# Small tables move into the first chunk of a load, two transposes move between two products, a norm moves ahead of index arithmetic, and an up-projection is cut 12, 2, 2

## The chip, the cores and the metric

One Trainium2 chip, all 8 cores. Every core runs the same program on its own two batches of the sixteen; nothing is exchanged between cores. The time is microseconds on the device of the slowest core, as the median of several runs.

## What is computed

A gated cross-attention layer and then a sparse feed-forward layer with product keys, all in float32. Per core: 2 batches (`b` is 0 or 1), 128 tokens, width 256.

```python
x = x + tanh(g_xattn) * xattn(layernorm(x), ctx, Wq, Wk, Wv, Wsk, Wsv, Wo)
x = x + tanh(g_ffn)   * ffn(layernorm(x), Wq, keys, e_down, e_up)

# xattn: q = concat[ctx, xn] @ Wq (32 heads of 8), keys and values from xn and from ctx (8 heads, shared by 4),
#        alibi bias, causal windows of 64 (ctx) and 32 (xn), softmax over both, @ Wo
# ffn:   sim1, sim2 = q1 . keys1, q2 . keys2  (4 heads, 128 keys each)
#        s1, i1 = top_k(sim1, 8); s2, i2 = top_k(sim2, 8)
#        final_scores, pk = top_k(s1[:, None] + s2[None, :], 8); index = i1 * 128 + i2 (clipped to 2048 rows)
#        hidden = silu(x . e_down[index]) * relu(final_scores)
#        out = sum over picks of hidden * e_up[index]
```

The kernel doesn't gather rows of e_down and e_up. It computes all 2048 hidden values of a token, multiplies them with a matrix of coefficients that is zero but at the picked rows, and multiplies by the whole of e_up.

## The kernel before

Each engine has its own instruction stream, written out by hand in one order; semaphores join the streams. Nothing is scheduled by a program, so the order of work is the order of the calls.

**Loads.** One queue (SyncE) issues all loads in order. `first` holds, per partition, what the attention's start needs: `load` at L291 brings it in two transfers, 256 KB that raise `chunk_loaded` (half 0 of the transposed context and of Wq) and 454 KB that raise `first_loaded` (half 1 of both, the key weights `wk_sb`, and the small tables: the identity `ident` for transposes, `ranks`, and `own_rows`). `second` (the other half of Wq, value weights, gates), `cb` (masks) and `wo` follow once x has landed.

**Start on TensorE.** `keep_warm(13)` issues 13 matmuls on constants that nobody reads. `ctx_project_q` then forms the context's share of the queries: for each of two halves `k`, two products of 128x256, which the profile shows as two rows each. `transpose_xn(b)` turns the normalised x of batch `b` (two transposes, two products of `xn` with `ident`), ScalarE copies the result to `xn_t`, and `ctx_project_k`, `project_q`, `project_k` and so on follow. Projections of x wait for `xn_t_ready`, `second_loaded` and `wk_spread` (VectorE's spread of the key weights, which waits for `first_loaded`). `max_scores(0)` is the first to need `cb`.

**Middle, on VectorE.** After attention of batch 1 VectorE adds the residual (L537), takes the statistics of the second norm (L463 to L465), and GpSimd computes the reciprocal root (`norm`, L331). `ffn_norm(1)` applies it (L468) and raises `xn2_ready`, for which TensorE's `transpose_xn2(1)` (L914) waits. Among these stand the steps that turn batch 0's picks into one-hot matrices: `top_match`, `top_names`, `top_places` (sums of the named indices, then their places, L609 to L622), `first_hots`, `one_hots`. The last two raise `hots_ready`.

**End, on TensorE.** `hidden(b, c)` (L955) computes the hidden values of quarter `c`, `coefficients(b, half)` (96 small matmuls of the one-hot matrices) the coefficients; VectorE's `activations(b)` multiplies the two in place (L648 for the first half, L653 for the second, raising `act_ready` twice). `up_project(b, groups)` (L986) is the last product, 16 groups `a` of 128 rows of e_up, each one matmul in the code and two rows in the profile. Batch 0's is cut in three, with `coefficients(1, 0)` and `coefficients(1, 1)` between. After it come `up_project(1)`, the residual (L659) and the store.

Of the kernel before, what the change touches and what calls it, by code (L numbers as in the profile page):

```python
# [18 lines left out]
KC = HID // 128  # L19
# [6 lines left out]
NH, NKV, D = 32, 8, 8  # L26
# [3 lines left out]
NC, NG4 = 2, 4  # L30
# [33 lines left out]
C_ALL = C_REP + NJ  # L64

F_CHUNK = B * T + HID
F_WK = KC * F_CHUNK
F_SMALL = F_WK + 2 * KC * NKV * D  # L70
F_ALL = F_SMALL + C_ALL
S_WQ = 0
S_WV = S_WQ + KC * HID
S_GATES = S_WV + 2 * KC * NKV * D
# [13 lines left out]
def program(nc, x, first, second, wo, fwq, keys_t, down_t, up, c_bf, c_iota, out):  # L88
    st = ExitStack()
    with st:  # L90
        def sb(name, shape, dt=F32):
            return st.enter_context(nc.sbuf_tensor(name, shape, dt))
# [4 lines left out]
        def sem(name):  # L97
            return st.enter_context(nc.semaphore(name))
# [3 lines left out]

        first_sb = sb("first_sb", [128, F_ALL])
        second_sb = sb("second_sb", [128, S_ALL])
        chunks = first_sb[:, 0:F_WK].rearrange("p (k w) -> p k w", w=F_CHUNK)
        ctx_sb = chunks[:, :, 0:B * T].rearrange("p k (b t) -> p b k t", t=T)
        wq_sb = [chunks[:, :, B * T:F_CHUNK], second_sb[:, S_WQ:S_WV].rearrange("p (k n) -> p k n", n=HID)]
        wk_sb = first_sb[:, F_WK:F_SMALL].rearrange("p (k n) -> p k n", n=NKV * D)
        wv_sb = second_sb[:, S_WV:S_GATES].rearrange("p (k n) -> p k n", n=NKV * D)
        small = first_sb[:, F_SMALL:F_ALL]  # L110
        gates = second_sb[:, S_GATES:S_ALL]
        wk_rep = sb("wk_rep", [128, 2 * KC, NKV, NJ, D])
        wo_sb = sb("wo_sb", [128, 2, HID])
# [74 lines left out]
        q_ps = [b0_ps[:, 0, 0:256], b0_ps[:, 1, 0:256]]  # L188
# [17 lines left out]
        chunk_loaded = sem("chunk_loaded")  # L206
        first_loaded = sem("first_loaded")
# [80 lines left out]
        @block.sync  # L288
        def _(sp):
            def load(dst, src, s):  # L290
                sp.dma_start(dst, src).then_inc(s, 16)  # L291

            load(x_all[:, :, :], x[:, :, :], x_loaded)
            load(first_sb[:, 0:F_CHUNK], first[:, 0:F_CHUNK], chunk_loaded)
            load(first_sb[:, F_CHUNK:F_ALL], first[:, F_CHUNK:F_ALL], first_loaded)

            sp.wait_ge(x_loaded, 16)
            load(second_sb[:, :], second[:, :], second_loaded)
            load(cb[:, :], c_bf[:, :], cb_loaded)
            load(wo_sb[:, :, :], wo[:, :, :], wo_loaded)  # L300

            sp.wait_ge(wo_loaded, 16)
            load(iotas[:, :], c_iota[:, :], iota_loaded)
            load(keys_sb[:, :, :], keys_t[:, :, :], keys_loaded)
            sp.wait_ge(keys_loaded, 16)
            for k in range(KC):
                load(fwq_sb[:, k, :], fwq[128 * k:128 * k + 128, :], fwq_loaded)
                sp.wait_ge(fwq_loaded, 16 * (k + 1))
            for i in range(PARTS):
                es = slice(E // PARTS * i, E // PARTS * (i + 1))  # L310
                load(down_sb[:, :, es], down_t.rearrange("(k p) n -> p k n", p=128)[:, :, es], down_loaded)
                sp.wait_ge(down_loaded, 16 * (i + 1))
            for i in range(PARTS):
                a = slice(NI1 // PARTS * i, NI1 // PARTS * (i + 1))
                load(up_sb[:, a, :], up.rearrange("(a p) n -> p a n", p=128)[:, a], up_loaded)
                sp.wait_ge(up_loaded, 16 * (i + 1))
            for b in range(B):
                sp.wait_ge(y_ready, b + 1)
                sp.dma_start(out[b, :, :], x_in[b][:, :]).then_inc(out_stored, 16)
            sp.wait_ge(out_stored, 16 * B)  # L320
# [127 lines left out]
        def _(dve):  # L448
# [3 lines left out]
            def mark(ins):  # L452

                steps["n"] += 1
                ins.then_inc(dve_step, 1)
                return steps["n"]
# [30 lines left out]
            def spread_q(s):  # L487
                b, c = divmod(s, NC)
                dve.wait_ge(q_projected, s + 1)
                if s == 0:  # L490
                    dve.wait_ge(first_loaded, 16)
                q = q_ps[c][:, 128 * b:128 * b + 128].rearrange("p (n q) -> p n q", n=NBLK)
                v.tensor_tensor(q_own[:, b, c], q.unsqueeze(2).broadcast_to([128, NBLK, NJ, QB]),  # L493
                                own_rows.unsqueeze(1).unsqueeze(3).broadcast_to([128, NBLK, NJ, QB]), ALU.mult).then_inc(q_ready, 1)
# [49 lines left out]
            def ffn_norm(b):  # L544
                dve.wait_ge(rstd2_ready, b + 1)
                norm_apply(x_in[b], mv2[b], rstd2[b], xn2[b], xn2_ready)
# [56 lines left out]
                rest = mark(v.tensor_tensor(w_rest[:, :], picks_t[:, 2, :], w_parts[b][:, 0, :], ALU.subtract))  # L603
                return val, rest

            def top_places(b, val, rest):

                dve.wait_ge(dve_step, val)
                named = mark(v.tensor_reduce(pick_i[:, :, :].rearrange("p a n -> p (a n)"), val_r[:, :, :], AX_X, ALU.add))  # L609
                dve.wait_ge(dve_step, rest)  # L610
                second = mark(v.tensor_copy(w_parts[b][:, 1, :], w_rest[:, :]))

                dve.wait_ge(dve_step, named)
                above = mark(v.tensor_scalar(beyond[:, :], pick_i[:, 0, :], float(NI1), float(NK - 1), ALU.is_ge, ALU.mult))
                v.tensor_scalar(picks[:, 0, :], pick_i[:, 0, :], float(NI1 - 1), None, ALU.min)
                dve.wait_ge(dve_step, above)
                placed = mark(v.tensor_tensor(picks[:, 1, :], pick_i[:, 1, :], beyond[:, :], ALU.max))
                dve.wait_ge(dve_step, second)
                v.tensor_tensor(w_parts[b][:, 2, :], w_rest[:, :], w_parts[b][:, 1, :], ALU.subtract)
                dve.wait_ge(dve_step, placed)  # L620
                link(v.transpose(picks_t[:, 0:2, :].rearrange("p a g -> p (a g)"), picks[:, 0:2, :].rearrange("p a n -> p (a n)")))
                link(v.tensor_copy(ib[:, :, :], picks_t[:, 0:2, :]))  # L622
# [3 lines left out]
            def first_hots(b):  # L626
                if b == 0:
                    dve.wait_ge(iota_loaded, 16)
                for half, qs in enumerate(halves):
                    v.tensor_tensor(hot1[b][:, qs], numbers(iota1, 2 * NI1), paired(ib[:, 0, :], half, 2 * NI1),  # L630
                                    ALU.is_equal).then_inc(hot1_made, 1)
# [65 lines left out]
            names = top_names(0, *matched)  # L697
            att_residual(1)
            ffn_stats(1)
            top_places(0, *names)  # L700
            ffn_norm(1)
            first_hots(0)
            one_hots(0)
            best = top_halves(1)
# [1 line left out]
            ranks_of = top_best(*pairs)  # L706
            activations(0)
            names = top_names(1, *top_match(1, *ranks_of))
            top_places(1, *names)
            first_hots(1)  # L710
            one_hots(1)
            activations(1)
# [4 lines left out]
        def _(pe):  # L717
            src = [ctx_sb, xn_t]

            def mm(out, lhs, rhs, start, stop):  # L720

                return nc.tensor.matmul(out, lhs, rhs, start=start, stop=stop, skip_group_check=True)  # L722

            def ctx_project_q():
                for k in range(KC):
                    pe.wait_ge(first_loaded if k else chunk_loaded, 16)
                    for c in range(NC):
                        mm(q_ps[c], wq_sb[0][:, k, 128 * c:128 * c + 128], ctx_sb[:, :, k, :], start=(k == 0), stop=False)

            def ctx_project_k():  # L730
                pe.wait_ge(wk_spread, 1)
                for c in range(NC):
                    to = k_ps[c].rearrange("p (b n a t) -> p a b n t", b=B, a=NSRC, t=QB)[:, 0]
                    for k in range(KC):
                        mm(to, wk_rep[:, k, NG4 * c:NG4 * c + NG4].rearrange("p h j d -> p (h j d)"),
                           ctx_sb[:, :, k, :].rearrange("p b (n t) -> p b n t", t=QB), start=(k == 0), stop=(k == KC - 1))
# [47 lines left out]
                    nc.tensor.matmul(to, one.broadcast_to([128, 128]), one.broadcast_to([128, 512]), start=True, stop=True)  # L784

            def transpose_xn(b):
                if b == 0:
                    pe.wait_ge(first_loaded, 16)
                pe.wait_ge(xn_ready, b + 1)
                for k in range(KC):  # L790
                    last = nc.tensor.transpose(xn_ps[b][:, k * T:(k + 1) * T], xn[b][:, k * 128:(k + 1) * 128], ident)
                last.then_inc(xn_transposed, 1)
# [195 lines left out]
                    last.then_inc(up_done, 1)  # L988

            keep_warm(13)  # L990
            ctx_project_q()
            transpose_xn(0)
            transpose_xn(1)
            ctx_project_k()
            project_q(0)
            project_k(0)
# [59 lines left out]
            hidden(1, 3)  # L1056
            up_project(0, range(12))
            coefficients(1, 0)
            up_project(0, range(12, 15))
            coefficients(1, 1)  # L1060
            up_project(0, range(15, 16))
            up_project(1)


# [108 lines left out]
```

## Time and profile before

| | |
|---|---|
| median of 3 runs | 96.62 us (96.57 to 96.68) |
| the profiled execution's own time | 96.45 us |
| its span, first to last instruction, slowest core (core 6) | 94.6 us |
| spans of the 8 cores | 93.3 to 94.6 us |
| TensorE busy (matmul) | 86.2 us, 91% of the span |
| VectorE, ScalarE, GpSimd busy | 60.1, 27.2, 6.8 us |
| chain that ended last | TensorE 72%, VectorE 13%, transfers 7% of the span |

The span runs from the first to the last instruction of a core; 1.85 us of the execution's time lie around it. Every row shown below is of the slowest core unless it says otherwise, and its times count from the start of that core's span.

### The profile page before, as it was taken

How to read it: one execution, taken by the hardware profiler on the slowest of the kernel's cores; microseconds unless marked ns; L12 is line 12 of the kernel's file. 1: busy time of each engine (PE TensorE's matmuls, PEld its weight loads, DVE VectorE, ACT ScalarE, POOL GpSimd, SP SyncE). 2: the span in 40 equal slices, each digit the busy share in tenths (PEclk: the TensorE clock that was granted, in tenths of full speed). 3: DMA queues.
4: the chain of work that ended last, by engine and by line, in shares of the span. 5: the costliest groups of instructions: out<-in, count | busy, mean ns of one | idle time of the engine just before them, and what ended most of it. 6: DMA issues, size and time to landing. Idle time of an engine off the chain costs nothing.

```text
span 94.6 us, 3498 instructions; the slowest of 8 cores (93.3 to 94.6 us)
## 1 busy us (share of the span) xinstructions
PE 86.2 (91%) x1561; PEld 72.7 (77%) x1561; DVE 60.1 (64%) x210; ACT 27.2 (29%) x50; POOL 6.8 (7%) x20
## 2 busy tenths in 40 slices
PE   6997999896799999898999996999999999979980
PEld 2355989685699777797889895999989988858860
DVE  4553085919109745296996799989958999652011
ACT  6200210603473209334638423363022200000000
POOL 7350030110000000100000020000000000000000
PEclk9999999999999999999999999999999999999999
DMA  1979423320332133331343223343220000001001
GB/s 23 251 175 337 187 55 98 111 89 29 118 108 71 50 118 114 106 82 54 104 111 108 52 68 111 111 111 86 62 91 0 0 0 0 7 7 55 0 0 55
DMA packets 6094, 7.84 MB, mean 83 GB/s; under 512 B 448, under 2 KB 4928, under 8 KB 6080
## 3 DMA queue, kind: packets, MB, share of 16 engines
q1 hardware_dynamic: 6080, 7.63, 27.5%
q8 instruction: 12, 0.20, 1.1%
q14 instruction: 2, 0.02, 0.1%
HBM read 7.36 MB, written 0.26 MB: 81 GB/s over the span
## 4 chain that ended last, share of the span: by engine, by line
PE 72%; DVE 13%; DMA 7%; issue 2%; ACT 2%; SPq 1%; POOL 1%
PE b_ps L722 30%; PE b_ps L986 15%; PE b_ps L955 13%; DMA first_sb<-first 7%; PE b_ps L923 4%; DVE m_neg L501 3%; PE b_ps L937 2%; PE b_ps L908 2%; PE b_ps L893 2%; PE b_ps L899 1%; DVE m_neg L500 1%; DVE x_all L537 1%; DVE stats L463 1%; PE b_ps L914 1%; DVE m_neg L499 1%
## 5 line engine op out<-in xcount | busy, mean ns | idle before, releaser
L955 PE MATMUL b_ps<-xn_t,down_sb 128*128 128x128 f32 x128 | 16.9, 280 | 0.0
L955 PEld LDWEIGHTS b_ps<-xn_t,down_sb 128*128 128x128 f32 x128 | 15.3, 191 | 0.5 <-issue 0.2
L986 PE MATMUL b_ps<-up_sb,hs 128*128 128x256 f32 x64 | 14.8, 383 | 0.3 <-DVE hs L653 0.3
L986 PEld LDWEIGHTS b_ps<-up_sb,hs 128*128 128x128 f32 x64 | 11.8, 190 | 2.2 <-issue 0.7
L377 ACT ACTIVATE probs<-b_ps 128x1024 f32<-128x1024 f32 x8 | 7.8, 1021 | 10.6 <-PE b_ps L722 10.6
L410 ACT ACTIVATE hs<-b_ps 128x512 f32<-128x512 f32 x8 | 4.8, 598 | 9.9 <-PE b_ps L955 9.9
L499 DVE TENSOR_REDUCE m_neg<-b_ps 128x4 f32<-128x256 f32 x4 | 1.7, 427 | 8.5 <-PE b_ps L722 8.5
L722 PEld LDWEIGHTS b_ps<-k_rep,q_own 32*128 32x128 f32 x192 | 6.1, 186 | 0.7 <-issue 0.2
L784 PE MATMUL b_ps<-const-bfloat16-1.0 128*128 128x512 bf16 x13 | 5.7, 630 | 0.8 <-PEq L1160 0.8
L722 PE MATMUL b_ps<-q_own,k_rep 32*128 32x128 f32 x128 | 5.5, 285 | 0.6 <-DVE m_rows L512 0.6
L722 PE MATMUL b_ps<-k_rep,q_own 32*128 32x128 f32 (+2 forms) x192 | 6.0, 265 | 0.0
L501 DVE TENSOR_REDUCE m_neg<-b_ps 128x8 f32<-128x1280 f32 x4 | 5.9, 1481 | 0.0
L722 PEld LDWEIGHTS b_ps<-q_own,k_rep 32*128 32x128 f32 x128 | 4.3, 186 | 1.2 <-DVE m_rows L512 0.9
L659 DVE SCALAR_TENSOR_TENSOR x_all<-b_ps,second_sb,x_all 128x256 f32<-128x256 f32 x2 | 1.0, 479 | 6.3 <-PE b_ps L986 6.3
L331 POOL TENSOR_TENSOR rstd<-var_eps,half_neg 128x1 f32<-128x1 f32 x4 | 2.2, 550 | 37.5 <-DVE var_eps L465 37.4
L653 DVE TENSOR_TENSOR hs<-b_ps,hs 128x256 f32<-128x256 f32 x8 | 2.8, 417 | 3.2 <-PE b_ps L722 3.2
L493 DVE TENSOR_TENSOR q_own<-b_ps,first_sb 128x512 f32<-128x512 f32 x4 | 2.7, 690 | 3.1 <-PE b_ps L722 3.1
L784 PEld LDWEIGHTS b_ps<-const-bfloat16-1.0 128*128 128x128 bf16 x13 | 1.8, 145 | 3.8 <-issue 3.8
L722 PE MATMUL b_ps<-cb 32*128 32x512 bf16 (+2 forms) x64 | 4.0, 323 | 0.6 <-ACT k_rep L359 0.6
L722 PE MATMUL b_ps<-probs,v_near 128*32 128x128 f32 x128 | 4.3, 275 | 0.0
L563 DVE FIND_INDEX8 top_i<-top_s,sims 128x8 uint32<-128x128 f32 x16 | 4.3, 284 | 0.0
L923 PE MATMUL b_ps<-xn_t,fwq_sb 128*128 128x128 f32 x32 | 4.1, 281 | 0.0
(109 smaller groups left out, 142.3 us busy)
## 6 DMA issues: line engine op xcount, KB each, us to landing
down_sb<-down_t SPq DMA_DIRECT2D x8, 256.0 KB, 2.8
up_sb<-up SPq DMA_DIRECT2D x8, 256.0 KB, 2.9
cb<-c_bf SPq DMA_DIRECT2D x1, 640.0 KB, 7.9
fwq_sb<-fwq SPq DMA_DIRECT2D x2, 256.0 KB, 3.1
first_sb<-first SPq DMA_DIRECT2D x1, 454.0 KB, 6.4
second_sb<-second SPq DMA_DIRECT2D x1, 385.0 KB, 6.4
x_all<-x SPq DMA_DIRECT2D x1, 256.0 KB, 2.7
first_sb<-first SPq DMA_DIRECT2D x1, 256.0 KB, 3.1
```

The costliest lines, as they stand in the source:

```text
L377: nc.scalar.activation(probs[b][:, kv:kv + 2, :], score_ps[s][:, 2 * pair:2 * pair + 2, :], ACT.Exp).then_inc(exp_done, 1)
L410: nc.scalar.activation(hs[b][:, 4 * c:4 * c + 4, :].rearrange("p a t -> p (a t)"), h_ps[c], ACT.Silu).then_inc(hs_ready, 1)
L493: v.tensor_tensor(q_own[:, b, c], q.unsqueeze(2).broadcast_to([128, NBLK, NJ, QB]), own_rows.unsqueeze(1).unsqueeze(3).broadcast_to([128, ...
L499: v.tensor_reduce(m_neg[s][:, :, 0], src[:, :, 0:KB], AX_X, ALU.max, negate=True)
L501: link(v.tensor_reduce(m_neg[s][:, :, 2:4], src[:, :, 192:512].rearrange("p g (n k) -> p g n k", n=2), AX_X, ALU.max, negate=True))
L563: last = v.max_index(top_i[:, half, h], top_s[b][:, half, h], sims[b][:, half, h])
L653: last = v.tensor_tensor(h, coef_of[:, 1, pair, 8 * c:8 * c + 8], h, ALU.mult)
L722: return nc.tensor.matmul(out, lhs, rhs, start=start, stop=stop, skip_group_check=True)
L784: nc.tensor.matmul(to, one.broadcast_to([128, 128]), one.broadcast_to([128, 512]), start=True, stop=True)
L923: last = nc.tensor.matmul(fq_ps[b][h // 2][:, h % 2 * T:(h % 2 + 1) * T], fwq_sb[:, k, h * 128:(h + 1) * 128], xn2_t[b][:, k, :], start=(k ...
L955: last = nc.tensor.matmul(h_ps[c][:, i * T:(i + 1) * T], down_sb[:, k, a * NK:(a + 1) * NK], xn2_t[b][:, k, :], start=(k == 0), stop=(k == ...
L986: last = nc.tensor.matmul(up_ps[b][:, 0:HID], hs[b][:, a, :], up_sb[:, a, :], start=(a == 0), stop=(a == NI1 - 1))
```

## The change

Four edits, none of which adds or removes an engine instruction.

1. `first` is packed in another order: the small tables stand behind half 0. The first transfer carries them too (652 instead of 512 floats per partition, 326 KB), the second 768 instead of 908 (384 KB). `spread_q(0)`, which needs `own_rows`, waits for `chunk_loaded`.
2. `ctx_project_q` takes the half `k` as an argument. Half 0, then both transposes of xn, then half 1. The transposes no longer wait for `first_loaded`.
3. `top_places` is split: `top_sums` (the sum and the second weight part) stays where it was, `ffn_norm(1)` follows, and the rest of `top_places(0)` comes behind it.
4. `up_project(0)` is cut 12, 2, 2 groups instead of 12, 3, 1.

```diff
+F_STEP = F_CHUNK + C_ALL
+F_WK = F_STEP + F_CHUNK
+F_ALL = F_WK + 2 * KC * NKV * D
...
-            load(first_sb[:, 0:F_CHUNK], first[:, 0:F_CHUNK], chunk_loaded)
-            load(first_sb[:, F_CHUNK:F_ALL], first[:, F_CHUNK:F_ALL], first_loaded)
+            load(first_sb[:, 0:F_STEP], first[:, 0:F_STEP], chunk_loaded)
+            load(first_sb[:, F_STEP:F_ALL], first[:, F_STEP:F_ALL], first_loaded)
...
                 if s == 0:
-                    dve.wait_ge(first_loaded, 16)
+                    dve.wait_ge(chunk_loaded, 16)
...
-            def top_places(b, val, rest):
+            def top_sums(b, val, rest):
 
                 dve.wait_ge(dve_step, val)
                 named = mark(v.tensor_reduce(pick_i[:, :, :].rearrange("p a n -> p (a n)"), val_r[:, :, :], AX_X, ALU.add))
                 dve.wait_ge(dve_step, rest)
                 second = mark(v.tensor_copy(w_parts[b][:, 1, :], w_rest[:, :]))
+                return named, second
+
+            def top_places(b, named, second):
...
-            top_places(0, *names)
+            summed = top_sums(0, *names)
             ffn_norm(1)
+            top_places(0, *summed)
...
-            def ctx_project_q():
-                for k in range(KC):
-                    pe.wait_ge(first_loaded if k else chunk_loaded, 16)
-                    for c in range(NC):
-                        mm(q_ps[c], wq_sb[0][:, k, 128 * c:128 * c + 128], ctx_sb[:, :, k, :], start=(k == 0), stop=False)
+            def ctx_project_q(k):
+                pe.wait_ge(first_loaded if k else chunk_loaded, 16)
+                for c in range(NC):
+                    mm(q_ps[c], wq_sb[0][:, k, 128 * c:128 * c + 128], ctx_sb[:, :, k, :], start=(k == 0), stop=False)
...
             def transpose_xn(b):
-                if b == 0:
-                    pe.wait_ge(first_loaded, 16)
                 pe.wait_ge(xn_ready, b + 1)
...
-            ctx_project_q()
+            ctx_project_q(0)
             transpose_xn(0)
             transpose_xn(1)
+            ctx_project_q(1)
             ctx_project_k()
...
             up_project(0, range(12))
             coefficients(1, 0)
-            up_project(0, range(12, 15))
+            up_project(0, range(12, 14))
             coefficients(1, 1)
-            up_project(0, range(15, 16))
+            up_project(0, range(14, 16))
             up_project(1)
```

On TensorE the start reads as follows before the change; products from `first_sb` are `ctx_project_q`, those with `xn` the transposes, those with `wk_rep` `ctx_project_k`.

```order
L784 MATMUL b_ps<-const-bfloat16-1.0 128x512 x13
L722 MATMUL b_ps<-first_sb 128x256 [waits chunk_loaded]
L722 MATMUL b_ps<-first_sb 128x256
L722 MATMUL b_ps<-first_sb 128x256 [waits first_loaded]
L722 MATMUL b_ps<-first_sb 128x256
L791 MATMUL b_ps<-first_sb,xn 128x128 [waits xn_ready,first_loaded]
L791 MATMUL b_ps<-first_sb,xn 128x128
L791 MATMUL b_ps<-first_sb,xn 128x128 [waits xn_ready]
L791 MATMUL b_ps<-first_sb,xn 128x128
L722 MATMUL b_ps<-first_sb,wk_rep 128x8x32 [waits wk_spread]
```

The same place on TensorE after it (its helper lines are L727 and L793):

```order
L788 MATMUL b_ps<-const-bfloat16-1.0 128x512 x13
L727 MATMUL b_ps<-first_sb 128x256 [waits chunk_loaded]
L727 MATMUL b_ps<-first_sb 128x256
L793 MATMUL b_ps<-first_sb,xn 128x128 [waits xn_ready]
L793 MATMUL b_ps<-first_sb,xn 128x128
L793 MATMUL b_ps<-first_sb,xn 128x128 [waits xn_ready]
L793 MATMUL b_ps<-first_sb,xn 128x128
L727 MATMUL b_ps<-first_sb 128x256 [waits first_loaded]
L727 MATMUL b_ps<-first_sb 128x256
L727 MATMUL b_ps<-first_sb,wk_rep 128x8x32 [waits wk_spread]
```

The four transposes stand ahead of the first instruction that waits for `first_loaded`.

On VectorE, where the picks of batch 0 meet the second norm of batch 1, before:

```order
L465 TENSOR_SCALAR var_eps_1<-mv_1 128x1 [waits dve_step]
L609 TENSOR_REDUCE pick_i<-val_r 128x64 [waits dve_step]
L611 CAST w_parts<-w_rest 128x32 [waits dve_step]
L614 TENSOR_SCALAR beyond<-pick_i 128x32 [waits dve_step]
L615 TENSOR_SCALAR picks<-pick_i 128x32
L617 TENSOR_TENSOR picks<-pick_i,beyond 128x32 [waits dve_step]
L619 TENSOR_TENSOR w_parts<-w_rest,w_parts 128x32 [waits dve_step]
L621 STREAM_TRANSPOSE picks_t<-picks 128x64 [waits dve_step]
L622 CAST ib<-picks_t 128x64 [waits dve_step]
L468 TENSOR_SCALAR xn_1<-x_all,mv_1,rstd_1 128x256 [waits rstd2_ready,dve_step]
```

And on VectorE after:

```order
L466 TENSOR_SCALAR var_eps_1<-mv_1 128x1 [waits dve_step]
L610 TENSOR_REDUCE pick_i<-val_r 128x64 [waits dve_step]
L612 CAST w_parts<-w_rest 128x32 [waits dve_step]
L469 TENSOR_SCALAR xn_1<-x_all,mv_1,rstd_1 128x256 [waits rstd2_ready]
L618 TENSOR_SCALAR beyond<-pick_i 128x32 [waits dve_step]
L619 TENSOR_SCALAR picks<-pick_i 128x32
L621 TENSOR_TENSOR picks<-pick_i,beyond 128x32 [waits dve_step]
L623 TENSOR_TENSOR w_parts<-w_rest,w_parts 128x32 [waits dve_step]
L625 STREAM_TRANSPOSE picks_t<-picks 128x64 [waits dve_step]
L626 CAST ib<-picks_t 128x64 [waits dve_step]
```

The norm stands ahead of six small instructions instead of behind them.

## Rows read from the trace of the kernel before

**Rows 1.** Span and granted clock of two cores
```profile
core 6: 94.6 us, clock 1.000
core 7: 93.3 us, clock 1.000
```

**Rows 2.** Chain that ended last, 1.6 to 9.7 us: start, length, what
```profile
1.64 6.44 DMA first_sb<-first
...
8.12 1.13 PE b_ps L722 x4
9.25 0.44 PE b_ps L791 x4
```

**Rows 3.** Timeline, 5 to 14 us: start, length, engine, line, what
```profile
5.66 0.58 DVE L468 TENSOR_SCALAR xn<-x_all,mv,rstd 128x256 f32<-128x256 f32 x1 [0.26 <-POOL rstd L331]
...
6.27 1.20 PE L722 MATMUL b_ps<-first_sb 128*128 128x256 f32 x4
8.10 0.90 DVE L484 COPY wk_rep<-first_sb 128x256 f32<-128x256 f32 x4 [1.87 <-DMA first_sb<-first]
...
11.26 0.61 PE L722 MATMUL b_ps<-xn_t,second_sb 128*128 128x128 f32 x4
...
11.71 1.00 POOL L341 COPY m_cols<-cb 128x128 bf16<-128x128 bf16 x4 [5.62 <-DMA cb<-c_bf]
...
13.35 0.61 PE L722 MATMUL b_ps<-cb 32*128 32x512 bf16 x8
```

**Rows 4.** Transfers: KB each, us from issue to landing
```profile
second_sb<-second SPq DMA_DIRECT2D x1, 385.0 KB, 6.4
...
first_sb<-first SPq DMA_DIRECT2D x1, 256.0 KB, 3.1
```

**Rows 5.** Issue of two loads, SyncE's timeline
```profile
1.17 0.90 SPq L291 DMA_DIRECT2D first_sb<-first  x2
3.41 0.33 SPq L291 DMA_DIRECT2D second_sb<-second  x1
```

**Rows 6.** Windows: busy time per engine, granted clock, DMA share, GB/s
```profile
2.40:4.70 2.30, 2.30 (x7) 0.90 (x6) 1.18 (x5) 0.67 (x1) 0.72 (x2) 1.00 1.03 250
```

**Rows 7.** Timeline of core 7, TensorE: the same four products
```profile
6.25 2.01 PE L722 MATMUL b_ps<-first_sb 128*128 128x256 f32 x8
```

**Rows 8.** Timeline, 54 to 58 us, TensorE, GpSimd and VectorE
```profile
54.20 2.84 PE L955 MATMUL b_ps<-xn_t,down_sb 128*128 128x128 f32 x24
...
55.83 0.55 POOL L331 TENSOR_TENSOR rstd<-var_eps,half_neg 128x1 f32<-128x1 f32 x1 [17.53 <-DVE var_eps L465]
...
57.80 0.44 PE L914 MATMUL b_ps<-first_sb,xn 128*128 128x128 f32 x2 [0.76 <-DVE xn L468]
```

**Rows 9.** Chain that ended last, 56.3 to 57.8 us
```profile
56.43 0.13 DVE beyond L614
...
57.33 0.42 DVE xn L468
```

**Rows 10.** Chain that ended last, 80 to 92 us
```profile
82.08 0.80 PE b_ps L722 x55
82.87 0.29 issue
83.16 0.70 PE b_ps L722 x41
...
83.88 0.77 DVE hs L653 x2
...
84.78 7.16 PE b_ps L986 x32
```

**Rows 11.** Timeline of VectorE, 60 to 85 us
```profile
62.94 1.65 DVE L554 MAX8 top_s<-sims 128x8 f32<-128x128 f32 x8 [0.24 <-ACT sims L405]
...
71.27 1.42 DVE L653 TENSOR_TENSOR hs<-b_ps,hs 128x256 f32<-128x256 f32 x4 [1.29 <-PE b_ps L722]
...
79.67 1.09 DVE L284 TENSOR_TENSOR probs<-probs,w_parts 128x512 bf16<-128x512 bf16 x3
```

More of the change, by code:

```diff
@@ L68 @@
 F_CHUNK = B * T + HID
-F_WK = KC * F_CHUNK
-F_SMALL = F_WK + 2 * KC * NKV * D
-F_ALL = F_SMALL + C_ALL
+F_STEP = F_CHUNK + C_ALL
+F_WK = F_STEP + F_CHUNK
+F_ALL = F_WK + 2 * KC * NKV * D
 S_WQ = 0
@@ L104, in program @@
         second_sb = sb("second_sb", [128, S_ALL])
-        chunks = first_sb[:, 0:F_WK].rearrange("p (k w) -> p k w", w=F_CHUNK)
+        chunks = first_sb[:, 0:2 * F_STEP].rearrange("p (k w) -> p k w", w=F_STEP)
         ctx_sb = chunks[:, :, 0:B * T].rearrange("p k (b t) -> p b k t", t=T)
         wq_sb = [chunks[:, :, B * T:F_CHUNK], second_sb[:, S_WQ:S_WV].rearrange("p (k n) -> p k n", n=HID)]
-        wk_sb = first_sb[:, F_WK:F_SMALL].rearrange("p (k n) -> p k n", n=NKV * D)
+        wk_sb = first_sb[:, F_WK:F_ALL].rearrange("p (k n) -> p k n", n=NKV * D)
         wv_sb = second_sb[:, S_WV:S_GATES].rearrange("p (k n) -> p k n", n=NKV * D)
-        small = first_sb[:, F_SMALL:F_ALL]
+        small = first_sb[:, F_CHUNK:F_STEP]
         gates = second_sb[:, S_GATES:S_ALL]
@@ L708, in _ @@
             names = top_names(1, *top_match(1, *ranks_of))
-            top_places(1, *names)
+            top_places(1, *top_sums(1, *names))
             first_hots(1)
@@ L1140 @@
     ctx_t = a(ctx_2048).transpose(0, 2, 1).reshape(BATCHES, KC, 128, T).transpose(2, 0, 1, 3)
-    first = packed(rows(L0_xattn_Wsk), rows(L0_xattn_Wk), consts["c_small"])
+    wk = packed(rows(L0_xattn_Wsk), rows(L0_xattn_Wk))
     def first_of(own):
-        return packed(*[part[:, k] for k in range(KC) for part in (ctx_t[:, own].transpose(0, 2, 1, 3), wq)], first)
+        ctx = ctx_t[:, own].transpose(0, 2, 1, 3)
+        return packed(ctx[:, 0], wq[:, 0], consts["c_small"], ctx[:, 1], wq[:, 1], wk)
     def x_of(own):
```

## The prediction, made before the changed kernel was run

> **What bounds the kernel now.** I read the spans of the cores first. The slowest core has 94.6 us, the quickest 93.3, all at full granted clock [rows 1], so no core is throttled, and what differs between them is waiting. Then I read the chain that ended last, because the change moves waits and removes no work. TensorE is nearly always at work, so time can only come from places where it stands still. Three such places are touched by the change, and the reader should see for each what TensorE waits for and how long.
>
> The first is the start. The chain stands on the second transfer of `first` until 8.08 us. Then come the two products of half 1 (1.13 us) and the transposes of xn (0.44 us), so `ctx_project_k` begins at 9.69 us [rows 2]. The timeline shows that nothing but the order holds the transposes back. The products of half 0 begin at 6.27 us and take 1.20, until 7.47, and VectorE has finished the second xn at 5.66 + 0.58 = 6.24 us [rows 3]. TensorE stands idle for some 0.65 us until the transfer lands.
>
> The second is the norm of batch 1. TensorE finishes quarter 2 of `hidden` at 54.20 + 2.84 = 57.04 us and then idles 0.76 us for `xn`; the reciprocal root that the norm needs had been ready since 55.83 + 0.55 = 56.38 us [rows 8]. Between stand six small VectorE instructions [rows 9].
>
> The third is the end. `coefficients(1, 1)` ends at 83.86 us. VectorE takes 0.77 us from 83.88 for its first two products, and another 0.13 pass before `up_project(1)` starts at 84.78, whereas TensorE has only one group of batch 0 left to fill that [rows 10].
>
> **Edit 1 and 2, the start.** With the transposes moved, TensorE runs them from 7.47 to about 7.91 us, inside its wait. The half 1 products start when the transfer lands, at 8.12, and end at 9.25; then `ctx_project_k` follows at once, since VectorE has spread the first half of the key weights by 8.10 + 0.90 / 2 = 8.55 us [rows 2, 3]. Gain: 9.69 - 9.25 = **0.44 us**.
>
> What can take it away is the first transfer, which becomes longer by 70 KB (72 thousand bytes). It now lands at 1.17 + 3.1 = 4.27 us [rows 4, 5]. At the 250 GB/s that flow then [rows 6], the extra bytes cost 0.29 us, which gives 4.56. The products of half 0 don't begin before 6.27 because the warming matmuls last until then. The slack is 1.7 us, so I cost it at nothing. Without that cover, each microsecond of lateness beyond some 6.5 us would be paid in full.
>
> When does the second transfer land? It has 70 KB less of its own, but stands behind 70 KB more. The loads land in the order of their issue: 4.27 and 8.08 us for the parts of `first`, 3.41 + 6.4 = 9.81 for `second`, 11.7 for `cb` [rows 2 to 5]. The bytes up to the end of `first` are the same, so I keep 8.08. If its own size alone counted, 72 thousand bytes at 250 GB/s would bring it 0.29 us earlier, to 7.8; TensorE, busy with the transposes until 7.91, would use 0.2 of that. So the bounds of this term are 0.44 and 0.64, and I take 0.44. The Trainium skill, page "DMA: Bandwidth & Descriptors", section "Queues, rings and completion order", bears on this: each DMA engine consumes the descriptors of a ring in ring order, and the increment of the semaphore lands only after every earlier write of that engine. The landings above agree with it. By that rule the sum stays at 1.64 us (below), and by the rule of own size it would be 1.84.
>
> Downstream of the start, everything up to 57 us hangs on TensorE or on engines that TensorE releases. TensorE reaches `project_q(0)` at 11.26 - 0.44 = 10.82, after `second` (9.81). It reaches the masks at 13.35 - 0.44 = 12.91, after `cb` (11.7) [rows 3 to 5]. Those are the next waits, with 1.0 and 1.2 us to spare.
>
> The gain is not the same on every core. On core 7 the four products run through in 2.01 us without a wait [rows 7], so there the start gains nothing. But that core is 1.3 us quicker than core 6 [rows 1] and doesn't set the time.
>
> **Edit 3, the norm.** VectorE comes out of the sums at 56.43 [rows 9], and the root is there since 56.38 [rows 8]. Adding a few hundredths for the signal, the norm starts at about 56.43 and ends 0.42 later at 56.85. With 0.05 for the release (57.75 to 57.80 in the old order) [rows 8, 9], TensorE may start at 56.90, which is before it is free (57.04). The idle time of 0.76 us goes entirely: **0.76 us**. The bounds: if the norm had to wait another 0.3 us for the root, TensorE would still idle 0.15 us, and the gain would be 0.6; it can't be more than 0.76. The six instructions and the norm together are the same work, so the one-hot matrices of batch 0 start when they did, 57.75 (before the shift from the start).
>
> Does VectorE become the limit later? Behind the one-hot matrices it waited 0.24 us for batch 1's similarities [rows 11]. These now come 0.76 us earlier relative to it, so VectorE takes 0.24 of that and is then late by 0.52 against TensorE. But it waits 1.29 us for the coefficients at 71.27 [rows 11], which swallows those 0.52. From there both engines run 1.20 us (0.44 + 0.76) ahead of the old times, so nothing of the gain is lost.
>
> **Edit 4, the end.** One group of `up_project` is worth 7.16 / 16 = 0.45 us [rows 10]. `coefficients(1, 1)` starts and ends 0.45 earlier (83.41 in old times), and VectorE's product and the release take it to 83.43 + 0.77 + 0.13 = 84.33. TensorE spends two groups, 0.90 us, from 83.41 to 84.31. So `up_project(1)` starts at 84.33 or so instead of 84.78: **0.44 us**. The new wait in `coefficients(1, 1)` is for the one-hot matrices, ready at 79.67 + 1.09 = 80.76, and TensorE comes at 82.08 - 0.45 = 81.63 [rows 10, 11], 0.9 us after. The bounds: if half of the 0.77 + 0.13 were not covered, 0.2; at most 0.49, when VectorE's wait vanishes.
>
> **The sum.** 0.44 + 0.76 + 0.44 = 1.64 us, the span 94.6 - 1.64 = 92.96. The profiled execution's own time was 96.45, which gives 94.81. The median of the runs is 96.62, 0.17 above it, so I predict 96.62 - 1.64 = 94.98, **95.0 us**.
>
> **The rivals.**
>
> *The second transfer lands earlier.* Its smaller size counts after all: another 0.2 us, 94.8 us. Against it speak the landings in order of issue. Chance 8%.
>
> *The start gains nothing.* Either the first transfer becomes late (beyond about 6.9 us), or the second comes later by 0.4 us, or the slowest core becomes one like core 7, on which nothing waited. 96.62 - 1.20 = 95.4 us. The slack of 1.7 us speaks against the first. Chance 6%.
>
> *The norm or the end gains less than half.* The root is late for the moved norm, or the act of VectorE isn't covered: 95.3 to 95.4 us. For it: the root is there only 0.05 us before it is needed. Against: a lateness of 0.15 is free. Chance 8%.
>
> *A stall of TensorE without a visible releaser moves or grows.* Inside `coefficients(1, 1)` core 6 stood 0.29 us on "issue" [rows 10]. Another one of that size on the slowest core: 95.3 us. One fewer: 94.7. Chance 7%, three quarters of it upward.
>
> *Slower.* The tables chain the transposes, and with them all of the start, to a first transfer that lands very late. If it landed at t, `ctx_project_k` would start at t + 1.20 + 0.44 + 1.13. The other edits win 1.20 us, so this decides from 9.69 + 1.20 = 10.89, that is from t = 8.1 us on; at t = 8.6 the time is 97.1 us. It needs the transfer to be twice as late as in the row, for 27% more bytes. Chance 3%.
>
> *The change doesn't do what it says.* The moved work waits for the same things by another path, and all stays within 0.2% of 96.6. The rows show no other wait of the transposes than the identity and xn. Chance 2%.
>
> **How the numbers follow.** The forecast holds with 66%, between 94.75 and 95.25 us, from the terms' bounds and from spans that vary with the landing. The rivals above are 8, 6, 8, 7, 3 and 2%. A range of 94.6 to 95.5 us takes in the forecast and all rivals but the last two, and leaves out about 1 in 10. Faster by over 0.2% (about what a measurement of this kernel can tell from no change): 95%, same 2%, slower 3%.
>
> **What would show it.** In the changed profile the transposes of xn should stand at about 7.5 us, ahead of the half 1 products, and these should start at the landing near 8.1. TensorE's wait for `xn` before L914's successor should be gone, with the norm directly behind the cast of L611's successor. `up_project(1)` should follow batch 0's last group with almost no idle time. VectorE's wait for the similarities should be gone, and its wait for the coefficients (now 1.29) should be about 0.8 us. The prediction is wrong if the first transfer lands after 6.5 us, if a wait for `second` or `cb` stands where the transposes were, or if the slowest core loses the gain in stalls of its own.

## The result: ratio 0.9869, no gain in the median, and a wait for up_sb in its place

| | before | changed kernel |
|---|---|---|
| ratio to before | 1 | 0.9869 (95% interval 0.9826 to 0.9911) |
| fastest execution | 95.9 us | 94.66 us |
| median of 18 executions | 96.55 us | 96.84 us |
| spans of the profiled execution | 93.3 to 94.6 us | 91.9 to 92.6 us on seven cores, 94.6 on core 2 |

The ratio, like those below, leaves out executions over 1.5% above the quickest of their kernel, which is most of the changed kernel's; but what is slow in these is one to three single cores, on either die (94.3 us or more, with the others below 94 and a granted clock of 0.98 or more on all), so their lateness is told here as the kernel's own. It is why the plain median of all 18 didn't fall, and the profile shows what one such core waits for. The forecast was 95.0 us (94.6 to 95.5). The ratio times 96.55 gives 95.3 us; the six executions behind it took 94.66 to 96.01 us, and in three of them too a core stands at 93.6 us or more.

**The seven cores.** Core 6, the slowest before, now has 92.1 us instead of 94.6. This is the chain that ended last on it, from 50 us on (start, length, what). It answers to [rows 9] and [rows 10].

```profile
53.54 2.68 PE b_ps L957 x24
56.22 0.28 PE b_ps L916 x2
...
72.36 5.18 PE b_ps L988 x24
77.54 1.30 PE b_ps L727 x96
78.84 1.06 PE b_ps L988 x4
79.90 1.47 PE b_ps L727 x96
81.37 8.10 PE b_ps L988 x36
```

VectorE no longer stands between the `hidden` rows and the transposes of the second xn, and the last `up_project` rows run without a wait in front. VectorE's timeline of the middle, same core:

```profile
55.44 0.17 DVE L612 CAST w_parts<-w_rest 128x32 bf16<-128x32 f32 x1
55.59 0.41 DVE L469 TENSOR_SCALAR xn<-x_all,mv,rstd 128x256 f32<-128x256 f32 x1
55.92 0.17 DVE L618 TENSOR_SCALAR beyond<-pick_i 128x32 f32<-128x32 f32 x1
...
69.52 1.42 DVE L657 TENSOR_TENSOR hs<-b_ps,hs 128x256 f32<-128x256 f32 x4 [0.67 <-PE b_ps L727]
```

The norm follows the cast directly, and VectorE's wait for the coefficients has shrunk from 1.29 us [rows 11] to 0.67.

**The start.** Timeline of TensorE on core 2, where the second transfer landed as late as on core 6 before [rows 2, 3]:

```profile
5.82 1.13 PE L727 MATMUL b_ps<-first_sb 128*128 128x256 f32 x4 [0.52 <-DMA first_sb<-first]
...
6.79 0.63 PE L793 MATMUL b_ps<-first_sb,xn 128*128 128x128 f32 x4
...
8.15 1.13 PE L727 MATMUL b_ps<-first_sb 128*128 128x256 f32 x4 [0.73 <-DMA first_sb<-first]
9.12 1.89 PE L727 MATMUL b_ps<-first_sb,wk_rep 128*128 128x256 f32 x8
```

The transposes lie inside the wait. From the half 1 products to `ctx_project_k` there are 9.12 - 8.15 = 0.97 us. In the same view of before, core 6, they were 9.53 - 8.12 = 1.41.

**The core that is late.** Core 2 gained as much up to 72 us and then lost it. TensorE's timeline:

```profile
69.83 2.94 PE L957 MATMUL b_ps<-xn_t,down_sb 128*128 128x128 f32 x24
74.48 5.45 PE L988 MATMUL b_ps<-up_sb,hs 128*128 128x256 f32 x24 [1.70 <-DMA up_sb<-up]
```

`up_project(0)` waits at its start for all eight transfers of `up_sb`. These are issued one at a time, each after the last has landed, behind eight of `down_sb` in the same manner. The chain of core 2 shows how the lateness adds up (length of each transfer of 256 KB):

```profile
48.84 2.71 DMA up_sb<-up
51.57 4.70 DMA up_sb<-up
56.28 2.70 DMA up_sb<-up
...
67.52 4.25 DMA up_sb<-up
71.79 2.64 DMA up_sb<-up
```

Of the sixteen in the whole chain eleven took 2.6 to 3.1 us and the other five 3.4 to 4.7. In the profile of before this wait was already near. On its core 3 the last part was issued at 49.40 + 21.13 - 0.37 = 70.2 us (0.37 is the issue itself) and so landed near 73.0 (2.9 us is the median length there), and TensorE came for it at 73.83:

```profile
49.40 21.13 SPq L291 DMA_DIRECT2D up_sb<-up  x8
```

```profile
73.83 2.43 PE L986 MATMUL b_ps<-up_sb,hs 128*128 128x256 f32 x10
```

So there were 0.8 us to spare where the edits bring TensorE 1.2 us or more forward.

### The profile page after: what moved, and what is told of

It reads as the page before. It is cut to its first block, busy times and chain, and to the rows that moved or that the text cites. A ratio compares the mean times of both kernels' runs of the same rounds, so it can differ in the third digit from the quotient of the medians.

```text
span 94.6 us, 3497 instructions; the slowest of 8 cores (91.9 to 94.6 us)
## 1 busy us (share of the span) xinstructions
PE 85.2 (90%) x1561; PEld 72.3 (76%) x1561; DVE 60.1 (64%) x210; ACT 27.2 (29%) x50; POOL 6.8 (7%) x20
## 4 chain that ended last, share of the span: by engine, by line
DMA 76%; PE 18%; SPq 1%; issue 1%; DVE 1%
DMA down_sb<-down_t 27%; DMA up_sb<-up 27%; PE b_ps L988 15%; DMA wo_sb<-wo 7%; DMA fwq_sb<-fwq 7%; DMA keys_sb<-keys_t 5%; DMA x_all<-x 4%; PE b_ps L727 3%; SPq L292 1%; DVE x_all L663 1%
## 5 line engine op out<-in xcount | busy, mean ns | idle before, releaser
L727 PEld LDWEIGHTS b_ps<-k_rep,q_own 32*128 32x128 f32 x192 | 6.1, 186 | 0.7 <-issue 0.2
L727 PE MATMUL b_ps<-q_own,k_rep 32*128 32x128 f32 x128 | 5.5, 285 | 0.6 <-DVE m_rows L513 0.6
L727 PE MATMUL b_ps<-k_rep,q_own 32*128 32x128 f32 (+2 forms) x192 | 6.0, 265 | 0.0
L727 PEld LDWEIGHTS b_ps<-q_own,k_rep 32*128 32x128 f32 x128 | 4.3, 186 | 1.2 <-DVE m_rows L513 0.9
L788 PE MATMUL b_ps<-const-bfloat16-1.0 128*128 128x512 bf16 x13 | 4.5, 522 | 0.8 <-PEq L1164 0.8
L727 PE MATMUL b_ps<-cb 32*128 32x512 bf16 (+2 forms) x64 | 4.0, 323 | 0.6 <-ACT k_rep L360 0.6
L727 PE MATMUL b_ps<-probs,v_near 128*32 128x128 f32 x128 | 4.3, 275 | 0.0
```

## Experiments

### The suspected wait taken away, and doubled

The first two kernels change only when TensorE asks for `up_sb`, in before and in the changed kernel.

```diff
                 if 0 in groups:
-                    if b == 0:
-                        pe.wait_ge(up_loaded, 16 * PARTS)
...
+                    if b == 0 and a % 2 == 0:
+                        pe.wait_ge(up_loaded, 16 * (a // 2 + 1))
                     last = nc.tensor.matmul(up_ps[b][:, 0:HID], hs[b][:, a, :], up_sb[:, a, :], start=(a == 0), stop=(a == NI1 - 1))
```

**before_parts.** 

> The kernel before, with one edit: up_project(0) no longer waits at its start for all eight transfers of up_sb, but in front of every second group for the transfer that holds it. Loads and their pacing stay. Theory A (the last transfer of up_sb is the next wait behind the gains): here TensorE comes to up_project(0) at about 74 us and the last transfer lands at about 70 us on core 6, but near 73.4 on cores 2 and 3, so the wait seldom shows before the change. Expected: same to slightly faster, 0 to 0.5 us under before, and less spread between executions. Theory B (the gains of the change vanish in stalls of TensorE that have no visible releaser, or at the start): no difference at all, ratio 1.000.

Measured: 96.28 us, before on the same chip 96.37; ratio 1.000 (0.997 to 1.003). Both theories allow this, so it doesn't decide between them. It does say that what after_parts gains isn't a gain that the edit brings by itself.

**after_parts.** 

> The changed kernel with the same edit (TensorE waits for the parts of up_sb one by one). Theory A: the wait of 1.7 us for up_sb, which stood on core 2 of the profiled execution, is gone; the time falls to 94.8 to 95.1 us in nearly every execution, 1.5 to 1.7 us under before, with a spread of a few tenths, and the profile shows no wait for up_sb over 0.1 us on any core. Theory B: median and spread stay as for the changed kernel (94.7 to 98 us), since what is late is something else.

Measured: 94.71 us, ratio 0.9851 (0.9824 to 0.9877); five of six executions lie between 94.47 and 94.87. All spans of the profile are 91.8 to 92.7 us and no core waits for `up_sb`. Loads were as late here as in the changed kernel, so it isn't a luckier chip. On core 7 SyncE issued the last part at 48.22 + 23.14 - 0.37 = 71.0 us. The shortest transfer of `up_sb` on this core took 2.6 us, so it landed at 73.6 or later. TensorE came at 71.90 and went on. The rows are SyncE's, TensorE's, and the windows (us, then busy time per engine, granted clock, DMA share, GB/s):

```profile
48.22 23.14 SPq L292 DMA_DIRECT2D up_sb<-up  x8
```

```profile
71.90 5.34 PE L987 MATMUL b_ps<-up_sb,hs 128*128 128x256 f32 x24
```

```profile
72.00:73.00 1.00, 1.00 (x7) 0.87 (x6) 1.00 (x6) 0.60 (x1) 0.00 (x0) 1.00 0.75 203
73.00:74.00 1.00, 1.00 (x6) 0.90 (x5) 0.93 (x5) 0.00 (x0) 0.00 (x0) 1.00 0.17 58
```

The old wait would have held TensorE at least 1.7 us. The edit that was worth nothing to before makes the changed kernel dependable. Theory B falls here.

The third kernel keeps the wait in its old place and makes the loads earlier, with two semaphores in turn.

```diff
-                load(up_sb[:, a, :], up.rearrange("(a p) n -> p a n", p=128)[:, a], up_loaded)
-                sp.wait_ge(up_loaded, 16 * (i + 1))
+                load(up_sb[:, a, :], up.rearrange("(a p) n -> p a n", p=128)[:, a], up_loaded[i % 2])
+                if i:
+                    sp.wait_ge(up_loaded[(i - 1) % 2], 16 * ((i + 1) // 2))
```

**after_pace2.** 

> The changed kernel with two transfers of up_sb in flight instead of one (two semaphores in turn; SyncE issues part i when part i-2 has landed), TensorE still waiting for all of them ahead of up_project(0). Theory A, in the form that the chain of sixteen transfers one behind the other is late: the last part lands 6 to 10 us earlier (near 60 to 64 us), the wait is gone, and the time is that of after_parts within 0.2 us. A rival to it: two in flight slow instruction loads or the output, and the time is above after_parts by 0.3 us or more. Theory B: as the changed kernel.

Measured: 94.56 us (94.36 to 94.74), ratio 0.9832 (0.9808 to 0.9856). The last part was issued between 53.7 and 61.4 us, depending on the core, against 65.1 to 71.8 in the changed kernel, so it is some 10 us earlier, where 6 to 10 were expected. The time is 0.15 us under that of after_parts, and the rival (0.3 us or more above it) is not seen.

The fourth adds one more transfer to the chain of the kernel before.

```diff
                 sp.wait_ge(down_loaded, 16 * (i + 1))
+            load(spare_sb[:, :, :], up.rearrange("(a p) n -> p a n", p=128)[:, 0:2], spare_loaded)
+            sp.wait_ge(spare_loaded, 16)
```

**before_extra.** 

> The kernel before, with the suspected cost added: one more transfer of 256 KB, into a tile that nobody reads, between down_sb and up_sb in the same chain, so that all parts of up_sb land some 2.9 us later (the last at 73 on core 6, up to 76 on the slowest). The rest is untouched. Theory A: cores 2 and 3 of the earlier profile would wait 2 us or more, so the time rises by 1 to 4 us over before and the executions spread as widely as those of the changed kernel. Theory B: no more than 0.3 us over before.

Measured: median 98.57 us (95.82 to 103.42) against 96.37 for before. The three quickest, 95.82 to 97.14, are as quick as before (ratio 1.001); the other nine took 97.37 us or more, in the same way as most of the changed kernel's. The profiled one has core 7 at 97.6 us, the others at 93.4 to 94.5. TensorE's timeline of core 7, and the windows of the same stretch (us, then busy time per engine, granted clock, DMA share, GB/s):

```profile
75.50 7.13 PE L990 MATMUL b_ps<-up_sb,hs 128*128 128x256 f32 x24 [2.57 <-DMA up_sb<-up]
```

```profile
74.00:75.00 1.00, 0.00 (x0) 0.00 (x0) 0.93 (x6) 0.00 (x0) 0.00 (x0) 1.00 0.72 225
75.00:76.00 1.00, 0.50 (x2) 0.48 (x3) 1.00 (x2) 0.00 (x0) 0.00 (x0) 0.91 0.01 3
76.00:77.00 1.00, 1.00 (x4) 0.82 (x3) 1.00 (x3) 0.00 (x0) 0.00 (x0) 0.50 0.00 0
77.00:78.00 1.00, 1.00 (x4) 0.73 (x3) 1.00 (x3) 0.00 (x0) 0.00 (x0) 0.50 0.00 0
78.00:79.00 1.00, 1.00 (x4) 0.82 (x3) 1.00 (x3) 0.00 (x0) 0.00 (x0) 0.50 0.00 0
79.00:80.00 1.00, 1.00 (x5) 0.83 (x5) 0.59 (x2) 0.00 (x0) 0.00 (x0) 0.88 0.00 0
80.00:81.00 1.00, 1.00 (x7) 0.87 (x6) 0.00 (x0) 0.00 (x0) 0.00 (x0) 1.00 0.00 0
```

The wait costs 2.57 us, and behind it the granted clock is 0.50 (1.2 GHz) from 76 to 79 us. The 24 rows take 7.13 us instead of 5.45 on core 2 above, where the engine had stood idle for 1.70 us and the clock stayed at 1.00. So a load that makes TensorE wait 2.57 us costs 4.25 in all, and theory A has its dose: the lateness put in comes back as the wait and the spread.

### The edits one by one

All three wait for `up_sb` by parts, as above, and have one edit of the change (parts_a has edits 1 and 2). parts_cut13 has all of them and another cut:

```diff
-            up_project(0, range(12, 14))
+            up_project(0, range(12, 13))
             coefficients(1, 1)
-            up_project(0, range(14, 16))
+            up_project(0, range(13, 16))
```

**parts_a.** 

> Edits 1 and 2 alone (tables in the first transfer, transposes between the halves), with TensorE waiting for up_sb part by part, so that late loads don't hide the gain. Theory A (each term as predicted): 0.3 to 0.45 us faster than before; on cores that wait for the second transfer of first, four transposes lie inside that wait and ctx_project_k starts right behind the half 1 products. Rival (the larger first transfer holds up the half 0 products): TensorE waits for it at 5.5 us or later, nothing or less than 0.15 us is gained.

**parts_b.** 

> Edit 3 alone (second norm ahead of the places), with TensorE waiting for up_sb part by part. Theory A: 0.76 us faster than before, the wait of TensorE for xn at 57 us gone, VectorE's wait for the coefficients of batch 0 shrunk from 1.29 to about 0.8 us. Rival (VectorE is late by what TensorE gained and the wait comes back at coefficients): under 0.4 us faster.

**parts_c.** 

> Edit 4 alone (12, 2, 2), with TensorE waiting for up_sb part by part. Theory A: 0.44 us faster than before, the wait of up_project(1) for VectorE (0.31 in the profile's rows) gone. Rival (coefficients(1, 1) now waits for the one-hot matrices): a wait of TensorE for hots appears and under 0.2 us is gained.

**parts_cut13.** 

> All four edits with the parts waits, and the up-projection cut 12, 1, 3 instead of 12, 2, 2. Theory A (with two groups VectorE's product is already covered): the same as with 12, 2, 2, within 0.1 us (94.8). Rival (part of VectorE's 0.9 us still shows with two groups): 0.1 to 0.4 us faster. If the one-hot matrices come too late for this cut, a wait for them shows and the time is up to 0.2 us above.

These ran on a chip on which loads came later: the last part of `up_sb` was issued at up to 74.8 us (parts_c), against 70.2 at most in the profile of before. Before itself had 98.62 us there (96.73 to 101.18), and the wait for `up_sb` is gone in all four. Their ratios to it hold that too, so I don't read the size of an edit from them: 0.9893 (0.9842 to 0.9944) for parts_a, 0.9836 (0.9753 to 0.9919) for parts_b, 0.9945 (0.9906 to 0.9985) for parts_c, 0.9851 (0.9748 to 0.9954) for parts_cut13. The profiles give the sizes better, since in each core three stretches can be taken by themselves. They also show each edit at its place, as expected. In parts_a the transposes lie inside the wait for the second transfer (1.24 us on core 3), and `ctx_project_k` starts 0.97 us after the half 1 products. In parts_b TensorE's wait for xn is gone, and VectorE's for the coefficients is 0.67 us. In parts_c `up_project(1)` no longer waits for VectorE, and no wait for the one-hot matrices has come. These are the sizes:

| kernel | cut | middle (median of 8 cores) | end (mean) | stall of TensorE in it (mean, cores) |
|---|---|---|---|---|
| before | 12, 3, 1 | 64.40 us | 17.70 us | 0.07 us, 2 |
| parts_a | 12, 3, 1 | 64.41 | 17.72 | 0.05, 2 |
| parts_b | 12, 3, 1 | 63.49 | 17.77 | 0.12, 3 |
| parts_c | 12, 2, 2 | 64.44 | 17.68 | 0.42, 8 |
| changed kernel | 12, 2, 2 | 63.49 | 17.52 | 0.22, 5 |
| parts_cut13 | 12, 1, 3 | 63.61 | 18.13 | 0.78, 8 |

The middle is from `ctx_project_k` to the first row of `up_project(0)`, the end from there to the last row of `up_project(1)`. Edit 3 gives 64.41 - 63.49 = 0.92 us, on nearly all cores to the hundredth. Edit 4 gives next to nothing in parts_c, and cutting further makes the end longer, where the same or less was expected: 18.13 us, or 17.86 without core 3, which has 20.04 with a drop of the clock (last section). What grows is a stall in `coefficients(1, 1)` that the profile puts down to "issue", to no releaser. Changed kernel, core 0, and parts_cut13, core 2:

```profile
78.30 1.13 PE L988 MATMUL b_ps<-up_sb,hs 128*128 128x256 f32 x4
79.37 0.89 PE L727 MATMUL b_ps<-probs 64*128 64x32 bf16 x57
80.73 0.65 PE L727 MATMUL b_ps<-probs 64*128 64x32 bf16 x39 [0.47 <-issue]
```

```profile
78.58 0.70 PE L987 MATMUL b_ps<-up_sb,hs 128*128 128x256 f32 x2
79.22 0.89 PE L727 MATMUL b_ps<-probs 64*128 64x32 bf16 x58
80.94 0.65 PE L727 MATMUL b_ps<-probs 64*128 64x32 bf16 x38 [0.83 <-issue]
```

It stands at one place of the program, wherever that is in time: behind matmul 54 or 55 of the 96 where the cut is 12, 3, 1 (in before too [rows 10]), 56 or 57 with 12, 2, 2, and 58 with 12, 1, 3. So the place moves by two for each group, which is two rows, taken out ahead of it. At about the end of `coefficients(1, 0)` one packet of the instruction queue moves, and TensorE goes on from the stall 2.1 to 3.0 us later (twelve cores of six kernels). Transfers of the changed kernel, core 0, 78.4 to 78.6 us (packets, MB, share of 16 engines):

```profile
q8 instruction: 1, 0.02, 29.1%
```

That gave theory S: TensorE runs into the end of the instructions that it has, and the next block, asked for at a fixed place of the program, needs its time. A group of `up_project` is 2 rows in 0.43 us, 96 small matmuls take 1.30 us. Each group taken out from between the two sets of coefficients takes 0.43 us from the time that the block has.

### Edit 4 against the instruction stall

On another chip, all four with two transfers of `up_sb` in flight, so that no load is in the way. paced_before has nothing of the change, paced_cut31 edits 1 to 3, paced_all all four, and paced_1132 this against paced_all:

```diff
-            up_project(0, range(12))
+            up_project(0, range(11))
             coefficients(1, 0)
-            up_project(0, range(12, 14))
+            up_project(0, range(11, 14))
             coefficients(1, 1)
             up_project(0, range(14, 16))
```

**paced_before.** 

> The kernel before, with two transfers of up_sb in flight, and nothing of the change. It is the base for the three kernels beside it, since no late load stands behind them. Expected: the median of before or up to 0.3 us under it, with fewer late executions, because what it takes away is a wait that the kernel before meets only now and then.

**paced_cut31.** 

> Two transfers of up_sb in flight, edits 1 to 3 of the change, the up-projection still cut 12, 3, 1. Theory S (edit 4 is paid back by a stall without a releaser inside coefficients(1, 1), since TensorE reaches its 57th matmul before the next block of instructions is there): 1.3 to 1.4 us under paced_before (0.44 and 0.91), only 0.1 to 0.2 above paced_all. Rival R (edit 4 brings its 0.44 us whatever the stall): 0.4 to 0.5 us above paced_all.

**paced_all.** 

> Two transfers of up_sb in flight and all four edits, as after_pace2, here beside its variants. Theory S: 1.5 us under paced_before, not 1.64 to 1.8; a stall of 0.2 to 0.5 us in coefficients(1, 1) on most cores. Rival R: 1.7 us or more under paced_before.

**paced_1132.** 

> As paced_all, with the up-projection cut 11, 3, 2: coefficients(1, 0) starts one group earlier, coefficients(1, 1) at the same time as with 12, 2, 2, and three groups instead of two lie between the request of the instruction block (which falls near the end of coefficients(1, 0)) and the 57th matmul of coefficients(1, 1). Theory S: the stall falls from 0.3 to under 0.1 us on most cores, and the time is 0.2 to 0.3 us under paced_all. Rival (the block comes at a time of its own, not so long after its request, or the one-hot matrices for coefficients(1, 0) are late): stall or a wait for hots stays, within 0.1 us of paced_all.

| kernel | median (range) | ratio to before (96.22 us) | end (mean) | stall (mean, cores) |
|---|---|---|---|---|
| paced_before | 96.13 us (95.88 to 96.71) | 0.9997 (0.9971 to 1.0024) | 17.71 us | 0.07 us, 2 |
| paced_cut31 | 94.81 (94.61 to 95.18) | 0.9863 (0.9830 to 0.9896) | 17.75 | 0.10, 3 |
| paced_all | 94.62 (94.40 to 94.86) | 0.9843 (0.9813 to 0.9873) | 17.59 | 0.28, 5 |
| paced_1132 | 94.23 (94.08 to 94.57) | 0.9812 (0.9782 to 0.9843) | 17.18 | 0.02, 1 |

The end of paced_1132 (core 3 here) has no stall:

```profile
76.25 1.37 PE L728 MATMUL b_ps<-probs 64*128 64x32 bf16 x96
77.54 1.56 PE L990 MATMUL b_ps<-up_sb,hs 128*128 128x256 f32 x6
79.04 1.37 PE L728 MATMUL b_ps<-probs 64*128 64x32 bf16 x96
80.33 8.16 PE L990 MATMUL b_ps<-up_sb,hs 128*128 128x256 f32 x36
```

Theory S holds. All four edits give 96.13 - 94.62 = 1.51 us where no load is late. Without edit 4 it is 96.13 - 94.81 = 1.32 (1.3 to 1.4 expected). So edit 4 gives 0.19 us of its 0.44 by the medians (rival R: 0.4 to 0.5) and 0.16 by the mean end.

The column of stalls misses those too short for a row of their own. The burst of 96 takes 1.30 us from its start to the next product where nothing holds it. Over the eight cores its mean is 1.49 us in paced_before, 1.54 in paced_cut31, 1.80 in paced_all and 1.38 in paced_1132; in paced_all, as in the changed kernel, no core is free of the stall. Edit 4 takes out 0.43 us and puts 1.80 - 1.54 = 0.26 back, which leaves the 0.17 that the ends show. With three groups kept between the coefficients, its 0.43 us come out whole (17.52 us on cores of paced_before without a stall, 17.09 or 17.10 on six cores of paced_1132). From paced_all to paced_1132 the medians fall by 0.39 us (0.2 to 0.3 expected) and the mean end by 0.41; the intervals of the two ratios just touch, so it is the ends that show this best. 94.23 us is the best kernel of this study, 2.0 us under before on that chip. That the block of instructions is what TensorE waits for is inferred from place and dose; no row names it, and what sets the time that the block takes stays open.

## Why the prediction was right, and where its steps were not

The measured 95.3 us lie within the range, above the 94.75 to 95.25 that the text held likeliest, and partly by luck: two steps missed, and the ratio is taken from the executions in which the one that missed most cost little. Point by point:

- **Edits 1 and 2, 0.44 us.** Right in place and size where the second transfer is waited for: 1.41 - 0.97 = 0.44. On core 0 the transposes waited 0.4 us for xn, since x landed late, and the half 1 products now stand behind them; part of the gain went there. On the mean of the eight cores `ctx_project_k` starts at 8.56 instead of 9.03 us.
- **The first transfer.** Expected at 4.56 us, landed at 1.17 + 4.6 = 5.77 on core 2. It took 3.3 to 4.7 us over the eight cores, against 3.0 to 3.8 before, so more than the 0.29 us of its extra bytes. The slack of 1.7 us was mis-sized twice: the warming matmuls end at 5.3 us on some cores, and there TensorE waited up to 0.5 us for the transfer. That was covered, as TensorE then waited for the second transfer anyway.
- **The second transfer.** It took 5.95 to 6.5 us on the cores that waited for it, against 5.6 to 6.44 before. The rival by which it lands earlier is not seen; the executions differ by more than its 0.2 us, so it isn't refuted either.
- **Edit 3, 0.76 us.** Right in mechanism, mis-sized: 0.92, above the bound of 0.76 ("it can't be more"). The idle time in the profile begins at the modelled end of the last matmul; without a wait the next one starts 0.16 us before that end (`hidden` is 2.84 us long in the timeline of [rows 8], and the transposes start 2.68 us after it began in the chain above).
- **VectorE's slack.** Right: its wait for the coefficients fell to 0.67 us (expected 0.8, less by the 0.15 that edit 3 gave more).
- **Edit 4, 0.44 us.** The wait for VectorE is gone as expected, but the step failed: it brought 0.16 to 0.19 us, because it left out the stall in the middle of `coefficients(1, 1)`, which grows by what the edit takes out ahead of it. The rival on a stall that moves or grows had this, at 7%, on one core. It came on all eight.
- **"Nothing of the gain is lost".** This failed. The prediction went through the downstream waits as far as `second` and `cb` and stopped there. It never asked when the last of `up_sb` lands, since core 6, on which it read everything, had room (its last part was issued near 67 us). Cores 2 and 3 had 0.8 to 0.9 us. Without this wait the median is 94.7 or 94.6 us instead of 96.8. The ratio is then 0.9851 or 0.9832 instead of 0.9869, which the intervals don't tell apart. The range held because the ratio is taken where the wait is short or absent.

## What to carry to other kernels

When an edit brings an engine forward by a microsecond, list every load that it will meet later and compare landing and need on all cores, not on the slowest alone: the next bound is often on another core. A chain of transfers, each issued after the last has landed, adds up the late ones, so give it two in flight or wait for its parts. And leave the engine slow instructions between two bursts of very short ones.

## What the runs showed of the hardware

- A transfer of 256 KB in a chain of single ones took 2.6 to 3.1 us in eleven of sixteen cases and up to 4.7 in the others (core 2 of the changed kernel). The eight issues of `up_sb` took 20 to 23 us per core in before and in the changed kernel, and up to 25.1 on the chip of the parts kernels; with two in flight they took 10.5 to 13.4 (after_pace2).
- TensorE's granted clock stayed at 1.00 behind an idle time of 1.70 us and fell to 0.50 behind one of 2.57 us, with 1.7 us lost in the rows that follow. In parts_cut13, core 3, it was 0.58 on average from 82 to 84 us, behind a stall of 1.22 us (windows below). So the length of the idle time alone doesn't tell these cases apart.

```profile
80.00:82.00 2.00, 0.78 (x63) 0.70 (x57) 0.41 (x1) 0.00 (x0) 0.00 (x0) 1.00 0.00 0
82.00:84.00 2.00, 2.00 (x31) 1.70 (x23) 1.42 (x4) 0.00 (x0) 0.00 (x0) 0.58 0.04 8
```

- In a burst of matmuls of 14 ns each TensorE stood still at the same place of the program in 13 of the 14 kernels, for 0.2 to 1.2 us, and on the mean of a kernel the longer the fewer groups stood ahead of it. That it had run out of instructions there is inferred.
